# A fused graph layer and routed attention: transposes of the exponentials and of the attention output move from TensorE to the DMA crossbar, with a fourth pipeline stage

### What does this kernel compute?

```python
def layernorm(x): return (x - mean(x)) / sqrt(var(x) + 1e-5)          # over the features

def gnn(h, adj, w, wq, wk):                                           # h (32, 256, 512)
    alpha = einsum('bno,bmo->bnm', h @ wq, h @ wk)
    alpha = softmax(maximum(alpha, 0) * (adj != 0), axis=1)
    return einsum('bnm,bmo->bno', alpha, h @ w)

def routed_attention(h, Wg, Wq, Wk, Wv, Wo):
    gate = sigmoid((h @ Wg)[..., 0])
    _, idx = top_k(gate, 128)                                         # half of the tokens
    a = take_along_axis(h, idx[..., None], axis=1)
    q, k, v = [(a @ W).reshape(32, 128, 16, 32) for W in (Wq, Wk, Wv)]
    p = softmax(einsum('bqhd,bkhd->bhqk', q, k) / sqrt(32), axis=-1)
    o = einsum('bhqk,bkhd->bqhd', p, v).reshape(32, 128, 512) @ Wo
    return zeros_like(h).at[arange(32)[:, None], idx].set(o * gate[idx])

x = x + gnn(layernorm(x), adj, w, wq, wk)
x = x + routed_attention(layernorm(x), Wg, Wq, Wk, Wv, Wo)
```

### What was edited?

Exponentials and attention output are split into fp16 parts before they are transposed, and the parts are transposed by DMA: eight transfers of 128 KB for the exponentials, two for the output. ScalarE makes the high parts from SBUF (`e_high`, and `o_s[0]`), GpSimd the low ones (`e_low`, and `o_s[1]`). The staging buffers lie in weight storage that is no longer read. The product of exponentials and values moves one period later, behind the q and k products; the output projection follows the message at the end of that period, and the gating of its rows with the scatter comes in a fourth stage (`late`, batch t - 3). The high part of the first y tile moves from VectorE to ScalarE. All eight PSUM banks are dealt out anew, and the order on every engine is new. The diff is cut; a line of "..." marks what is left out.

```diff
+        e_s = [w_split[1][p] for p in range(2)]
...
         o_norm = sb("o_norm", [P, HEADS, DH])
+        o_s = [w_split[0][p][:, TC, :] for p in range(2)]
...
-        ps_xqk = [S[0], S[1]]
-        ps_ot = S[2]
-        ps_z = B[3]
-        ps_picked = S[2][:, 0:2]
-        ps_proj = S[3]
-        ps_alpha = S[3]
+        ps_xt = [B[0], B[1]]
+        ps_xqk = [B[2], B[3]]
+        ps_y = [S[0], B[0]]
+        ps_z = S[1]
+        ps_sel = [S[3], B[0]]
+        ps_picked = B[1][:, 0:2]
+        ps_alpha = S[2]
+        ps_q, ps_k = S[0], S[1]
+        ps_o = [B[2], B[3]]
         ps_scores = S
-        ps_et = S
-        ps_sel = [B[2], B[3]]
-        ps_q, ps_k, ps_v = B[2], B[3], B[0]
-        ps_y = [B[1], B[2]]
-        ps_xt = [B[0], B[1]]
-        ps_msg = [B[1], B[2]]
-        ps_o = [B[3], B[0]]
+        ps_v = B[2]
+        ps_msg = [B[0], B[1]]
+        ps_proj = B[3]
         ps_bound = [B[2], B[2], S[2], B[2]]
 
 
...
+            period(BATCHES - 1, end - 1, 1, gnn=True, attn=True, tail=True, late=True, nxt=False)
...
+            def turn_e(p, b, i, ready):
+                sp.wait_ge(ready, b * GROUPS + i + 1)
+                sp.dma_start_transpose(e_t[p][:, i, :, :], e_s[p][:, i, :]).then_inc(e_t_loaded, 16)
+
+            def turn_o(p, b, ready):
+                sp.wait_ge(ready, b + 1)
+                sp.dma_start_transpose(o_t[p][:, :, :], o_s[p]).then_inc(o_t_loaded, 16)
...
+                if tail:
+                    turn_e(0, t - 2, 0, e_hi_ready)
+                    turn_e(1, t - 2, 0, e_lo_ready)
+                    for i in range(1, GROUPS):
+                        turn_e(0, t - 2, i, e_hi_ready)
+                    for i in range(1, GROUPS):
+                        turn_e(1, t - 2, i, e_lo_ready)
...
+            def e_low(b, i):
+                pool.wait_ge(e_hi_ready, b * GROUPS + i + 1)
+                pool.tensor_tensor(e_s[1][:, i, :], e[:, i, :, :].rearrange("p k n -> p (k n)"), e_s[0][:, i, :],
+                                   ALU.subtract).then_inc(e_lo_ready, 1)
+
...
+                if late:
+
+                    buf, before = slot(half, par, 3)
...
+                if attn:
+                    pool.wait_ge(z_ready, (t - 1) * TC + TC)
+                    for c in range(TC):
+                        pool.wait_ge(xn2_hi_ready, (t - 1) * TC + c + 1)
+                        pool.tensor_tensor(xn2_s[1][:, c, :], xn2[:, c, :], xn2_s[0][:, c, :], ALU.subtract)\
+                            .then_inc(xn2_lo_ready, 1)
...
+                if tail:
+                    for i in range(1, GROUPS):
+                        e_low(t - 2, i)
...
+                if tail:
+                    for i in range(2):
+                        pool.wait_ge(o_sum_ready, (t - 2) * 2 + i + 1)
+                        pool.tensor_tensor(
+                            o_norm[:, 8 * i:8 * i + 8, :], o_sum[:, 8 * i:8 * i + 8, :],
+                            o_rec[:, 8 * i:8 * i + 8].unsqueeze(2).to_broadcast([P, 8, DH]),
+                            ALU.mult).then_inc(o_norm_ready, 1)
+                    pool.wait_ge(o_hi_ready, t - 2 + 1)
+                    pool.tensor_tensor(o_s[1], o_norm[:, :, :].rearrange("p h d -> p (h d)"), o_s[0], ALU.subtract)\
+                        .then_inc(o_lo_ready, 1)
...
+                if attn:
+                    e_low(t - 1, 0)
...
+            def e_high(b, i):
+                act.wait_ge(e_ready, b * GROUPS + i + 1)
+                act.activation(e_s[0][:, i, :], e[:, i, :, :].rearrange("p k n -> p (k n)"), ACT.Copy)\
+                    .then_inc(e_hi_ready, 1)
+
...
+                if late:
+                    buf_h, half_h = slot(half, par, 3)
+                    act.wait_ge(proj_psum, h + 1)
+                    if reused(half_h):
+                        act.wait_ge(gated_added[buf_h], half_h * 16)
+                    act.activation(gated[buf_h][:, :], ps_proj[:, :], ACT.Copy, scale=gate_out[buf_h][:, 0:1])\
+                        .then_inc(gated_ready, 1)
...
+                if attn:
+                    for c in range(TC):
+                        act.wait_ge(xn2_ready, a * TC + c + 1)
+                        act.activation(xn2_s[0][:, c, :], xn2[:, c, :], ACT.Copy).then_inc(xn2_hi_ready, 1)
+                if gnn and not second(t):
+                    xqk_high(0)
+                if tail:
+                    e_high(f, 2)
+                    e_high(f, 3)
+                if gnn:
+                    xqk_high(1)
+                if gnn and not first(t):
+                    high(y[0][:, 0, :], ps_y[0][:, :], y_psum, g * TC + 1, y_hi_ready)
...
+                if attn:
+                    high(q_t[0][:, :, :].rearrange("p k n -> p (k n)"), ps_q[:, :], q_psum, a + 1, q_hi_ready)
+                if nxt:
+                    xn_high()
+                if attn:
+                    high(k_t[0][:, :, :].rearrange("p k n -> p (k n)"), ps_k[:, :], k_psum, a + 1, k_hi_ready)
...
+                    high(y[0][:, 1, :], ps_y[1][:, :], y_psum, g * TC + 2, y_hi_ready)
...
-                    last.then_inc(e_ready, 1)
-
+                    act.wait_ge(o_norm_ready, f * 2 + 2)
+                    act.activation(o_s[0], o_norm[:, :, :].rearrange("p h d -> p (h d)"), ACT.Copy)\
+                        .then_inc(o_hi_ready, 1)
...
-            periods(act, period)
+                    exponentials(a, 0)
+                    exponentials(a, 1)
+                    e_high(a, 0)
+                    exponentials(a, 2)
+                    e_high(a, 1)
+                    exponentials(a, 3)
...
+                if tail:
+                    dve.wait_ge(e_ready, f * GROUPS + GROUPS)
+                    dve.reciprocal(o_rec[:, :], e_sum[:, :]).then_inc(o_rec_ready, 1)
...
                                                  in1=gate_row[:, :], op0=ALU.mult, op1=ALU.mult,
                                                  accum_out=z[:, c:c + 1]).then_inc(z_ready, 1)
-                if tail:
-                    low(o_t[1][:, :, :].rearrange("p k n -> p (k n)"), ps_ot[:, :],
-                        o_t[0][:, :, :].rearrange("p k n -> p (k n)"), ot_hi_ready, f + 1, ot_lo_ready)
-
...
-                if gnn and not second(t):
+                if gnn:
                     xqk_low(1)
+                    if not first(t):
+                        y_low(0)
...
+                if nxt:
+                    normalise(0, xn, x_in[buf_n], g + 1, rstd1_ready, xn_ready)
...
+                if attn:
+                    low(k_t[1][:, :, :].rearrange("p k n -> p (k n)"), ps_k[:, :],
+                        k_t[0][:, :, :].rearrange("p k n -> p (k n)"), k_hi_ready, a + 1, k_lo_ready)
+                if tail:
+
+                    for i in range(2):
+                        dve.wait_ge(o_cross_ready, f * 2 + i + 1)
+                        dve.tensor_tensor(o_sum[:, 8 * i:8 * i + 8, :],
+                                          ps_o[i][:, :].rearrange("p (h s d) -> p h s d", s=2, d=DH)[:, :, 0, :],
+                                          o_cross[:, 8 * i:8 * i + 8, :], ALU.add).then_inc(o_sum_ready, 1)
+                if gnn:
+                    y_low(1)
...
-                        low(e_t[1][:, i, :, :].rearrange("p k n -> p (k n)"), ps_et[i][:, :],
-                            e_t[0][:, i, :, :].rearrange("p k n -> p (k n)"), et_hi_ready,
-                            a * GROUPS + i + 1, et_lo_ready)
...
-                if gnn:
-                    xqk(1, range(2))
-                if tail:
-                    pe.wait_ge(o_norm_ready, f * 2 + 2)
-                    for k in range(KC):
-                        last = pe.transpose(ps_ot[:, k * P:k * P + P],
-                                            o_norm[:, :, :].rearrange("p h d -> p (h d)")[:, k * P:k * P + P],
...
+                def y_product(m):
+                    product(ps_y[m][:, :], KC, lambda p, k: x_t[p][:, m, k, :],
+                            lambda p, k: w_split[2][p][:, k, :]).then_inc(y_psum, 1)
...
+                if tail:
+                    pe.wait_ge(v_lo_ready, f + 1)
...
+                elif gnn:
+                    pe.wait_ge(xn_t_loaded[par], (half + par) * 32)
...
+                if late:
+                    pe.wait_ge(gated_ready, h + 1)
+                if gnn:
+                    xqk(2)
+                    xqk(3).then_inc(xqk_psum, 1)
+                if attn:
+                    if tail:
+                        pe.wait_ge(e_ready, f * GROUPS + GROUPS)
+                    pe.wait_ge(z_ready, a * TC + TC)
+                    for c in range(TC):
+                        last = pe.transpose(ps_z[:, c * P:c * P + P], z[:, c:c + 1].to_broadcast([P, P]), ident[:, :])
+                    last.then_inc(z_psum, 1)
+                if gnn and not first(t):
+                    y_product(0)
...
+                    if gnn:
+                        pe.wait_ge(y_lo_ready, g * TC + 1)
+                    if second(t):
```

(189 more changed lines are left out.)

248 lines of the change are left out of this document (79 added, 169 removed).

### Where does the old version spend its time?

How to read it: one execution, slowest core, us unless ns; L and a number is a source line. 1 busy time by engine, 2 the same in 40 slices (tenths; PEclk the granted TensorE clock), 3 DMA queues, 4 the chain that set the end, 5 groups by cost and what they waited for, 6 DMA issues and landing times. The chain is left out here.

```text
span 1152.5 us, 28579 instructions
## 1 busy us (share of the span) xinstructions
PE 1065.7 (92%) x11268; PEld 759.7 (66%) x11268; DVE 918.0 (80%) x2222; ACT 598.4 (52%) x1775; POOL 352.3 (31%) x435
## 2 busy tenths in 40 slices
PE   4778999999999999999999999999999999999984
PEld 1555676777667677766767776667677766767752
DVE  6788878877887888788787878888787888788763
ACT  1373555545555554455555445555544555555443
POOL 2264322333222233322223332232333323223221
PEclk9988999999999999999999999999999999999997
DMA  8211333322232233122313313232222223223110
GB/s 318 55 38 38 74 54 59 75 68 51 64 73 68 41 73 73 46 68 68 73 36 73 73 46 72 64 73 42 67 73 58 60 64 73 54 55 65 29 28 10
DMA packets 100065, 74.65 MB, mean 65 GB/s; under 512 B 67648, under 2 KB 75840, under 8 KB 100032
## 3 DMA queue, kind: packets, MB, share of 16 engines
q1 hardware_dynamic: 95424, 65.81, 21.3%
q0 software_dynamic: 4608, 8.39, 5.7%
HBM read 32.77 MB, written 25.17 MB: 50 GB/s over the span
## 5 line engine op out<-in xcount | busy, mean ns | idle before, releaser
L547 ACT ACTIVATE e<-bank,s_bias,unscale 128x128 f32<-128x128 f32 x512 | 225.0, 467 | 7.2 <-DVE s_bias L824 7.2
L396 POOL TENSOR_TENSOR o_norm<-o_sum,o_rec 128x256 f32<-128x256 f32 x64 | 38.1, 615 | 512.9 <-DVE o_sum L697 512.9
L547 ACT ACTIVATION_READ_ACCUMULATOR e<-bank,s_bias,unscale 128x1 f32 x512 | 110.4, 216 | 0.0
L404 POOL TENSOR_TENSOR xn_s_lo<-xn,xn_s_hi 128x512 f16<-128x512 f32 x64 | 91.9, 1455 | 45.5 <-ACT xn_s_hi L503 45.5
L880 PE MATMUL bank<-sel_t_hi,w_hi 128*128 128x128 f16 x1024 | 98.9, 219 | 2.2 <-DVE sel_t_lo L756 1.7
L880 PE MATMUL bank<-sel_t_hi,w_lo 128*128 128x128 f16 x1024 | 99.0, 219 | 0.0
L880 PE MATMUL bank<-sel_t_lo,w_hi 128*128 128x128 f16 x1024 | 98.9, 219 | 0.0
L446 ACT ACTIVATE xqk_t_hi<-bank 128x512 f16<-128x512 f32 x64 | 38.0, 594 | 107.8 <-PE bank L880 107.7
L820 DVE TENSOR_REDUCE s_max<-bank 128x4 f32<-128x512 f32 x128 | 88.6, 693 | 1.1 <-PE bank L940 1.1
L427 POOL TENSOR_TENSOR w_lo<-xn,w_hi 128x512 f16<-128x512 f32 x62 | 70.4, 1155 | 46.4 <-ACT w_hi L530 46.4
L539 ACT ACTIVATE al_exp<-al_relu,al_bias,unscale 128x256 f32<-128x256 f32 x64 | 37.9, 593 | 86.2 <-DVE al_bias L805 86.2
(11 more groups left out here) (156 smaller groups left out, 2741.0 us busy)
## 6 DMA issues: line engine op xcount, KB each, us to landing
x_in<-in_x SPq DMA_DIRECT2D x32, 512.0 KB, 4.1
out<-x_mid SPq DMA_DIRECT2D x32, 512.0 KB, 4.9
adj_in<-in_adj_t SPq DMA_DIRECT2D x32, 256.0 KB, 2.9
w_raw<-in_gnn_wq_t SPq DMA_DIRECT2D x1, 1024.0 KB, 5.4
w_raw<-in_gnn_wk_t SPq DMA_DIRECT2D x1, 1024.0 KB, 8.3
w_raw<-in_gnn_w SPq DMA_DIRECT2D x1, 1024.0 KB, 11.3
w_raw<-in_wq SPq DMA_DIRECT2D x1, 1024.0 KB, 11.7
w_raw<-in_wk SPq DMA_DIRECT2D x1, 1024.0 KB, 13.8
```

What stands on the lines that cost most here:

```text
L396: pool.tensor_tensor(o_norm[:, 8 * i:8 * i + 8, :], o_sum[:, 8 * i:8 * i + 8, :], o_rec[:, 8 * i:8 * i + 8].unsqueeze(2).to_broadcast([P, ...
L404: pool.tensor_tensor(xn2_s[1][:, c, :], xn2[:, c, :], xn2_s[0][:, c, :], ALU.subtract)\
L547: last = act.activation(e[:, i, j, :], ps_scores[i][:, j * P:j * P + P], ACT.Exp, bias=s_bias[:, h:h + 1], scale=unscale_scores, accum_out ...
```

### How long did it take before?

| What | Before |
|---|---|
| median of three runs | 1153.95 us |
| the profiled execution | 1154.3 us, its span 1152.5 us |
| TensorE busy | 1065.7 us (92%) |
| VectorE busy | 918.0 us (80%) |
| ScalarE busy | 598.4 us (52%) |
| GpSimd busy | 352.3 us (31%) |
| hardware DMA queue, share of 16 engines | 21.3% |
| granted TensorE clock, mean | 0.985 of full speed |

### Faster or slower?

The edit cost 7.7% of the run time.

The changed kernel takes 1243.2 us, the median of four runs (1242.4 to 1244.55), against 1154.6 us for the kernel before (1153.57 to 1155.35): a ratio of 1.0769, 95% interval 1.0751 to 1.0788. It is slower, and far outside the predicted range of 1050 to 1112 us. The profiled span is 1241.0 us.

The account below looks back on a forecast made before the run. TensorE was taken to set the pace, at 33.4 us a batch. From 1154 us, 30 steady batches x 2.9 = 87 us gained and 9 us of longer drain gave 1076 us, range 1050 to 1112 us.

Parts of the forecast that it names:

- What is added lies on other engines: GpSimd's five more subtractions a batch, some 6 us, and ScalarE's splits, whose source alone changes, were given no cost in time.
- The rest of the sum: Terms besides the added work: 30 steady batches x 2.9 = 87 us gained, 9 us longer drain, 1076 us in all.
- gain of 2.9 us a batch: On TensorE: transposes and the gate-logits wait removed, together 3.3 us a batch, less 0.4 us for returning waits.
- longer drain of 9 us: At the kernel's end: the deeper pipeline adds two transfers of about 3.3 us and a split, some 9 us.
- The late gating: ScalarE's sixteen exponentials, 7.5 us, must end before it; TensorE's work ahead of it is longer, so no stall expected.
- the 0.4 us a batch: On TensorE: allowance for waits that come back, taken from 3.3 us a batch to leave 2.9 us.
- The rival: DMA queue: twelve transposing transfers a batch, 3.3 us each, one at a time, 40 us; about 1340 us; slower 0.10.

### Why was the prediction wrong?

**The main cause.** On VectorE the operation that makes the pick matrix, a plain operation from SBUF to SBUF (fp32 in, fp16 out) of 0.27 us, is held while GpSimd runs its subtractions back to back. In the kernel before it started when GpSimd's two subtractions were over (608.89 + 2.89 = 611.78 us in the batch whose rows stand further down):

```profile
612.70 0.47 DVE L740 TENSOR_SCALAR pick<-rank_row,rank 128x128 f16<-128x128 f32 x2
```

The change moves these two behind GpSimd's scatter and a wait for the gate logits, so that the pick now meets them, and puts three more subtractions right behind them. One pick of a batch ends only with this row of five, and TensorE, which needs the pick next, waits: 128.1 us over the kernel, 4.16 us in the batch shown, with about 5.2 us at half clock (1.2 GHz) behind it. With the pick in a form that also writes an accumulator, and the small operations on the gate logits as one in that form (without the low half of those logits), all else being equal, the kernel took 1075.65 us in place of 1243.2 us. TensorE then waits 126.6 us less for the pick and is busy for 51.3 us less, at full clock; a wait for the late gating, 10 us longer, takes a part of that back, and the profiled span is 167.3 us shorter.

**"What is added lies on other engines."** This is the step that failed. The prediction priced GpSimd's five added subtractions at some 6 us a batch on an engine that was busy for under a third of the span, and so at nothing. It asked whether GpSimd had the time, not what VectorE would be doing meanwhile. Five runs agree on what happens, two of them against what I had expected of them:

- Three such subtractions added to the kernel before, with no transfer and no new order, took it from 1155.3 to 1215.5 us.
- The three added subtractions that stand beside the pick, held back until it was made, left the changed kernel at 1106.9 us: beside the two that the new order puts there alone, TensorE's wait for the pick was 13.7 us.
- Moving three operations of two elements ahead of the pick made one of them last 6.9 us, to the end of the row, and the kernel 1290.0 us with the accumulator form of the pick and 1295.4 us with the plain one. I had expected 1070 us and 1225 to 1245 us: a plain operation that meets the row first is held in the pick's place, not the pick as such.
- Without the eight transposing transfers of the exponentials the pick stayed at 2858 ns and the kernel at 1242.6 us: the traffic of these transfers has no part in it.

The Trainium skill, page "SBUF — State Buffer", section "Who interferes with whom", states the mechanism: VectorE and GpSimd share a pair of SBUF ports under an exclusive lock, plain copies, casts and `tensor_scalar` of VectorE can need it, and the form that also writes its accumulator does not. The runs agree: at most 0.35 us for the accumulator form of the pick beside the row, 2.83 us mean for the plain one. That it is these ports that hold the pick is the Trainium skill's word; the runs show only which operations are held, and beside what. The Trainium skill has the loser blocked for the whole instruction of the other; here the pick was held over the rest of five GpSimd instructions, from 611.55 to about 617.1 us. The Trainium skill also says there that DMA and the engines do not contend, and the run without the eight transfers agrees.

**The sign was in the trace of the kernel before.** Two products with the gate row, of the same size and line, took 0.69 and 1.64 us in one batch, and the long one stands beside GpSimd's two subtractions. It reads two tiles in SBUF and writes an accumulator too, so an accumulator alone does not keep an operation from being held. The timeline of the kernel before, VectorE and GpSimd:

```profile
608.52 0.69 DVE L715 SCALAR_TENSOR_TENSOR z_junk<-xn,gate_row 128x512 f16<-128x512 f32 x1
...
609.13 1.64 DVE L715 SCALAR_TENSOR_TENSOR z_junk<-xn,gate_row 128x512 f16<-128x512 f32 x1
```

```profile
608.89 2.89 POOL L404 TENSOR_TENSOR xn_s_lo<-xn,xn_s_hi 128x512 f16<-128x512 f32 x2 [1.32 <-ACT xn_s_hi L503]
```

An operation whose time has two levels, read against the other engine's timeline, would have put a price on the added GpSimd work. In the changed kernel these products end before the subtractions start and all take 0.68 to 0.69 us: the new order took the hold off them, and laid it on the pick.

**The rest of the sum held, in part by luck.** The prediction's gain of 2.9 us a batch from the transposes that leave TensorE, its longer drain of 9 us and its total of 1076 us describe the kernel in which the pick is not held: 1075.65 us. From the first to the last addition of the graph layer's result to x that kernel takes 957.7 us (55.9 to 1013.6 us), against 1052.5 us before (52.3 to 1104.8 us): a gain of 94.8 us, or 3.1 us a batch over 31 batches, where 87 us were forecast. Its drain behind them is 60.1 us against 47.7 us, 12.4 us longer, and its start 3.6 us longer, 16 us where 9 were forecast. The terms were off by 8 and 7 us against each other, so that the total fits to a microsecond is luck. The late gating, for which the prediction expected no stall of TensorE, made it wait 9.6 us in all in the changed kernel and 19.7 us in this one, 28 times at most 0.7 us; the 0.4 us a batch that the sum left for waits that come back covers some 12 us of that.

**The rival was the wrong one.** The way to the slow side that the prediction named, twelve transposing transfers a batch of 3.3 us each, one at a time, did not happen. In the queue's timeline of the changed kernel (start us, us, what) they follow each other at 1.2 to 1.7 us, and the product that needs them waits once in the whole kernel:

```profile
605.08 1.65 SPq L336 DMA_TRANSPOSE e_t_hi<-w_hi  x1
606.77 1.26 SPq L336 DMA_TRANSPOSE e_t_lo<-w_lo  x1
608.07 4.44 SPq L336 DMA_TRANSPOSE e_t_hi<-w_hi  x3
614.93 3.81 SPq L336 DMA_TRANSPOSE e_t_lo<-w_lo  x3
```

**What stays open.** In the kernel before with three more subtractions VectorE got in between two of them; in the changed kernel the pick was held to the end of the row of five, and with the three held back to the end of the row of two (611.71 + 2.85 = 614.56 us; the pair of picks ends at 614.85 us, and one takes 0.27 us). The runs do not show what decides that. Nor was the accumulator form of the pick run with the small operations left as they were.

### What carries over to other kernels?

Work moved to GpSimd is not free just because GpSimd is idle: look at what VectorE does in that stretch, and whether a plain copy, cast or `tensor_scalar` from SBUF to SBUF there stands on the critical path. If it does, start the GpSimd row after it, or give the VectorE operation a form that is not held, as the accumulator form of `tensor_scalar` was here (a gain of 168 us); a product of two SBUF tiles was held with an accumulator too. A group of equal instructions with two levels of duration is the place to look first.

### What did the runs show of the hardware that was not expected?

- A plain VectorE operation can be held over several GpSimd instructions in a row, however small: 5.6 us for a pick of 128x128, 6.9 us for a cast of 128x2, both to the end of the row. Operations of 128x1 were not held (0.15 to 0.21 us).
- Beside the same row, the comparison with one PSUM operand (0.48 us), a cast out of PSUM (0.68 us) and the accumulator forms of `tensor_scalar` (0.34 us) ran undisturbed.
- A wait of 4.16 us on TensorE was followed by about 5.2 us at a granted clock of 0.50; the stretch from the first product with the pick to the first one at full pace took 622.62 - 617.45 = 5.17 us, and the same products in the kernel with the accumulator forms, at full clock, 633.24 - 630.22 = 3.02 us. So in this batch the clock adds some 2.1 us to a wait of 4.16 us; over the kernel TensorE's busy time fell by 51.3 us, 1.6 us a batch, when the wait went.
